# Five of 26 embedding lookups moved from gathers to one-hot matmuls, gathers issued back to back, set-up reordered

## The diff under test

Fields are reordered so that the five tables of 1000 rows take positions 0 to 3 and 13. Each of these tables lies on chip (`small`) as eight chunks of 128 rows, side by side. TensorE spreads the low seven bits of the ids over the partitions, VectorE compares them with the partition number (`onehot`), and for every tile one matmul per field fetches eight candidate rows, of which VectorE keeps that of the right chunk (multiply by `chosen`, then a sum over chunks). The other 21 fields are still gathered, with no waits between the gathers. ScalarE now writes `diag`. The transposes of the low 13 weights into `v0` and half of VectorE's additions to `folded` come after or inside the moments of tile 0. The input DMAs are issued in another order, and the PSUM banks are shared out anew.

```diff
-PARTS = [(0, 13, COL_A), (13, 23, COL_B), (23, 26, COL_B + 10)]
-PAUSES = (5, 9, 13, 18, 23, 26)
+ORDER = [2, 6, 7, 9, 0, 1, 3, 4, 5, 8, 10, 11, 12, 16, 13, 14, 15, 17, 18, 19, 20, 21, 22, 23, 24, 25]
+PARTS = [(0, 13, COL_A, 4), (13, 23, COL_B, 14), (23, 26, COL_B + 10, 23)]
+SMALL = [0, 1, 2, 3, 13]
+PICKS = [(0, 2), (2, 4), (4, 5)]
+CHUNKS = 8
+CROWS = P
+CBITS = 7
+CWIDTH = CHUNKS * EMB
+NEEDS = [2, 3, 3]
...
-RING = [0, 1, 2, 3, 4, 5, 7]
+RING = [0, 1, 2, 3, 4, 5]
...
-                for part, (f0, f1, _) in enumerate(PARTS):
-                    for f in range(f0, f1):
-                        if f in PAUSES and f > f0:
-                            pool.wait_ge(s_got[t][part], 16 * (f - f0))
+                for part, (_, f1, _, g0) in enumerate(PARTS):
+                    for f in range(g0, f1):
                         pool.indirect_dma_start(
                             rows[t][:, f, :], None, tables[f],
                             bass.IndirectOffsetOnAxis(ap=idx[:, t, f:f + 1], axis=0)).then_inc(s_got[t][part], 16)
-                    if f1 in PAUSES:
-                        pool.wait_ge(s_got[t][part], 16 * (f1 - f0))
...
+            def broadcast():
+                pe.wait_ge(s_place, 1)
+                for e in range(len(SMALL)):
+                    nc.tensor.matmul(bank[RING[e]][:], with_dims(ident[0:len(SMALL), e:e + 1], (0, P)), placef[:],
+                                     start=True, stop=True).then_inc(s_bc, 1)
+
+            def look_up(t, picks):
+                for pick in picks:
+                    e0, e1 = PICKS[pick]
+                    b, col = ARRIVE[t > 0][pick]
+                    if t == 0 and pick == 2:
+                        pe.wait_ge(s_pick, 1)
+                    for e in range(e0, e1):
+                        c = col + (e - e0) * CWIDTH
+                        mm = nc.tensor.matmul(bank[b][:, c:c + CWIDTH], onehot[:, e, t * P:(t + 1) * P], small[:, e, :],
+                                              start=True, stop=True)
+                    mm.then_inc(s_em, 1)
...
             def moments(t):
                 pe.wait_ge(s_pa, t + 1)
+                pe.wait_ge(s_diag, (t + 1) * len(PARTS))
+                pe.wait_ge(s_pick, (t + 1) * len(PICKS))
...
-            for q in range(len(SETUP)):
+            broadcast()
+            for q in range(DONE["fold"]):
                 make(q)
-            pe.wait_ge(s_sf, len(SETUP))
+            pe.wait_ge(s_oh, len(SMALL))
+            pe.wait_ge(s_small, 16)
+            look_up(0, (0, 1, 2))
+            for q in range(DONE["fold"], DONE["v1"]):
+                make(q)
+            pe.wait_ge(s_sf, DONE["v1"])
             pe.wait_ge(s_pad, 1)
-            pe.wait_ge(s_vec, 32)
-            pe.wait_ge(s_wt, 48)
             for t in range(TILES):
                 moments(t)
+                if t < TILES - 1:
+                    pe.wait_ge(s_e0, t * STEPS + 3)
+                    pe.wait_ge(s_eg, t * STEPS + 3)
+                    look_up(t + 1, (0, 1))
                 if t:
                     layer2(t - 1)
                 pe.wait_ge(s_e0, t * STEPS + STEPS)
+                if t < TILES - 1:
+                    look_up(t + 1, (2,))
+                if t == 0:
+                    pe.wait_ge(s_eg, STEPS)
+                    pe.wait_ge(s_pick, 2 * len(PICKS))
+                    for q in range(DONE["v1"], len(SETUP)):
+                        make(q)
+                    pe.wait_ge(s_sf, len(SETUP))
+                    pe.wait_ge(s_vec, 32)
+                    pe.wait_ge(s_wt, 48)
                 z2_low()
...
+            def spread(t, part):
+                f0, f1, col, _ = PARTS[part]
+                act.wait_ge(s_turn[part], t + 1)
+                for r in range(QUADS):
+                    ins = nc.scalar.activation(diag[:, :, f0:f1, r], prod[:, :, col:col + f1 - f0], ACT.Identity,
+                                               scale=quad[:, r:r + 1])
+                ins.then_inc(s_diag, 1)
...
             for t in range(TILES):
                 evict(t)
...
+                if t < TILES - 1:
+                    spread(t + 1, 0)
                 act.wait_ge(s_z2, t + 1)
...
                 relu1(t)
+                if t < TILES - 1:
+                    spread(t + 1, 1)
+                    spread(t + 1, 2)
...
+            for e in range(len(SMALL)):
+                dve.wait_ge(s_bc, e + 1)
+                nc.vector.tensor_scalar(onehot[:, e, :], bank[RING[e]][:], placef_of[:, 0:1], None,
+                                        ALU.is_equal).then_inc(s_oh, 1)
...
+            for c in range(CHUNKS):
+                nc.vector.tensor_scalar(chosen[:, :, 0:4, c], partf[:, :, 0:4], float(c), None, ALU.is_equal)
+                ins = nc.vector.tensor_scalar(chosen[:, :, 4, c], partf[:, :, HALF], float(c), None, ALU.is_equal)
...
+            def pick(t):
...
+                    nc.vector.tensor_tensor(
+                        picked[:, 0:n, :, :],
+                        bank[b][:, col:col + n * CWIDTH].rearrange("p (f c k) -> p f c k", f=n, k=EMB),
+                        with_dims(chosen[:, t, e0, 0:1], (CHUNKS, n), (1, CHUNKS), (0, EMB)), ALU.mult).then_inc(s_pick, 1)
+                    dve.wait_ge(s_pick, t * len(PICKS) + i + 1)
+                    nc.vector.tensor_reduce(rows[t][:, SMALL[e0]:SMALL[e0] + n, :],
+                                            picked[:, 0:n, :, :].rearrange("p f c k -> p f k c"), mybir.AxisListType.X,
+                                            ALU.add).then_inc(s_sum, 1)
...
-                for r in range(QUADS):
-                    nc.vector.tensor_scalar(diag[:, :, f0:f1, r], prod[:, :, col:col + n], quad[:, r:r + 1], None, ALU.mult)
...
+            pick(0)
...
             half_a(0)
+            half_b(0)
             dve.wait_ge(s_sf, DONE["ctB"])
             cross = cross_b(folded, ct[1])
             add(cross, 0, False)
+            bands(0, 0, 2)
             add(cross, 1, True)
-            half_b(0)
-            bands(0)
+            bands(0, 2, STEPS)
             for t in range(1, TILES):
+                pick(t)
                 half_a(t)
                 half_b(t)
                 bands(t)
```

## The program it belongs to

```python
e = jnp.stack([tbl_0[ids[:, 0]], ..., tbl_25[ids[:, 25]]], axis=1)   # 512 samples x 26 fields x 32, float32
def _cin_layer(x_prev, x0, W, b):
    return jnp.einsum('bik,bjk,hij->bhk', x_prev, x0, W) + b[None, :, None]
x1 = _cin_layer(e, e, W1, b1)                  # 128 maps
x2 = _cin_layer(x1, e, W2, b2)                 # 128 maps
z = jnp.sum(jnp.concatenate([x1, x2], axis=1), axis=-1)
h = jnp.concatenate([z, dense_ctx], axis=1)    # 256 + 16
h = jnp.maximum(h @ W_top1 + b_top1, 0.0)      # 512
h = jnp.maximum(h @ W_top2 + b_top2, 0.0)      # 256
y = h @ W_top3
```

## The kernel as it stood

| | before |
|---|---|
| time, median of 3 runs | 220.05 us (219.54 to 223.38) |
| profiled execution: time, span | 219.79 us, 218.1 us |
| TensorE busy | 152.8 us (70%), x1193 |
| VectorE busy | 97.0 us (44%), x341 |
| ScalarE busy | 56.9 us (26%), x156 |
| GpSimd busy | 110.1 us (50%), x110 |
| mean granted TensorE clock | 0.836 |
| chain that ended last | POOL 40%, DMA 28%, issue 15%, PE 15% |

### Its profile

How to read it: one execution, slowest core, us unless ns; L and a number is a source line. 1 busy time by engine, 2 the same in 40 slices (tenths; PEclk the granted TensorE clock), 3 DMA queues, 4 the chain that set the end, 5 groups by cost and what they waited for, 6 DMA issues and landing times.

```text
span 218.1 us, 3081 instructions
## 1 busy us (share of the span) xinstructions
PE 152.8 (70%) x1193; PEld 146.9 (67%) x1193; DVE 97.0 (44%) x341; ACT 56.9 (26%) x156; POOL 110.1 (50%) x110
## 2 busy tenths in 40 slices
PE   7779948050699696008999970099999403999995
PEld 7679947040699695008999960099999303999994
DVE  3400899934923391246226804443366046431000
ACT  2036638030035302000454020006611200355013
POOL 5535576855755575556655665556655750000000
PEclk9979996755589999655899996559999955899999
DMA  5960000000000000001000000000000100000000
GB/s 174 391 199 12 14 6 9 3 12 9 12 12 11 14 11 12 9 9 12 14 10 12 12 9 9 9 12 14 10 11 12 12 9 3 3 0 0 3 0 0
DMA packets 5216, 5.97 MB, mean 27 GB/s; under 512 B 2225, under 2 KB 4401, under 8 KB 5202
## 3 DMA queue, kind: packets, MB, share of 16 engines
q0 software_dynamic: 3328, 1.71, 5.8%
q1 hardware_dynamic: 1410, 2.52, 3.5%
q10 hardware_dynamic: 464, 1.54, 1.9%
HBM read 5.77 MB, written 0.00 MB: 26 GB/s over the span
## 4 chain that ended last, share of the span: by engine, by line
POOL 40%; DMA 28%; issue 15%; PE 15%; DVE 1%; ACT 0%; POOLq 0%
POOL rows L204 40%; DMA rows<-in_tbl_dram,idx 27%; PE bank L259 4%; PE bank L260 2%; PE bank L305 2%; PE bank L266 1%; PE bank L270 1%; PE bank L273 1%; DMA idx<-in_ids_dram 1%; PE bank L312 1%; PE bank L292 0%; PE bank L290 0%; PE bank L295 0%; PE bank L279 0%; DVE diag L466 0%
## 5 line engine op out<-in xcount | busy, mean ns | idle before, releaser
L204 POOL DMA_INDIRECT rows<-in_tbl_dram,idx x104 | 109.4, 1052 | 69.4 <-DMA rows<-in_tbl_dram,idx 43.4
L259 PE MATMUL bank<-diag,prod 128*128 128x108 f32 x256 | 58.3, 329 | 45.7 <-DVE prod L630 45.7
L259 PEld LDWEIGHTS bank<-diag,prod 128*128 128x128 f32 x256 | 45.5, 223 | 46.6 <-issue 46.6
L260 PE MATMUL bank<-diag,prod 128*77 128x64 f32 x256 | 40.8, 245 | 0.0
L260 PEld LDWEIGHTS bank<-diag,prod 128*77 128x77 f32 x256 | 36.0, 170 | 0.0
L380 ACT COPY t<-bank 55x256 f32<-55x256 f32 (+2 forms) x48 | 14.1, 294 | 82.8 <-PE bank L260 82.5
L493 DVE COPY t<-bank 13x128 f32<-13x128 f32 (+1 forms) x64 | 16.8, 263 | 35.4 <-PE bank L260 34.8
L458 DVE STREAM_TRANSPOSE prod<-rows 128x416 f32<-128x416 f32 (+2 forms) x12 | 7.9, 658 | 48.4 <-DMA rows<-in_tbl_dram,idx 48.4
L466 DVE TENSOR_SCALAR diag<-prod,quad 128x416 f32<-128x416 f32 (+2 forms) x48 | 17.0, 485 | 0.0
L388 ACT COPY t<-bank 128x432 f32<-128x432 f32 x32 | 14.8, 514 | 0.0
L630 DVE TENSOR_TENSOR prod<-bank,prod 128x364 f32<-128x364 f32 x32 | 14.5, 527 | 0.0
(11 more groups left out here) (55 smaller groups left out, 162.5 us busy)
## 6 DMA issues: line engine op xcount, KB each, us to landing
rows<-in_tbl_dram,idx POOLq DMA_INDIRECT x104, 2.4
wt<-in_W_top_dram SPq DMA_DIRECT2D x2, 512.0 KB, 10.6
w2t<-in_w2t_dram ACTq DMA_DIRECT2D x1, 832.0 KB, 6.5
w2t<-in_w2t_dram SPq DMA_DIRECT2D x1, 832.0 KB, 9.7
w1t<-in_w1t_dram ACTq DMA_DIRECT2D x1, 640.0 KB, 8.3
w1p<-in_w1p_dram SPq DMA_DIRECT2D x1, 521.0 KB, 6.3
idx<-in_ids_dram SPq DMA_DIRECT2D x1, 39.0 KB, 8.1
dctx<-in_dctx_dram ACTq DMA_DIRECT2D x1, 32.0 KB, 8.0
```

Source lines behind the costliest of these rows:

```text
L204: pool.indirect_dma_start(rows[t][:, f, :], None, tables[f], bass.IndirectOffsetOnAxis(ap=idx[:, t, f:f + 1], axis=0)).then_inc(s_got[t][p ...
L259: nc.tensor.matmul(m0[:, a0:a0 + JW * QUADS], prod[:, G, 0:P], mov, start=True, stop=True)
L260: mm = nc.tensor.matmul(m1[0:M1, a1:a1 + J1 * QUADS], prod[:, G, P:P + M1], mov[:, JLOW * QUADS:], start=True, stop=True)
```

## Forecast, written ahead of the run

It took TensorE with its hand-overs as the bound once gathers left the path: 48 us to the first moments plus 139 us for four tiles and deferred transposes, 187 us of span, 189 us of time, range 179 to 199 us.

## Measured

Run time went down by 7.8%.

The changed kernel takes 203.8 us (median of 10 runs) against 220.05 us: ratio 0.9216, 95% interval 0.9174 to 0.9257. It is faster, but by 16 to 17 us where 31 us was forecast, and it lies outside the range of 179 to 199 us.

What follows compares the result with a forecast made beforehand.

Steps and rivals of the forecast that it cites:

- the hand-over: Between tiles: ScalarE spreads parts 1 and 2 only after relu1, idling TensorE about 4.5 us a tile.
- a short last step: Before tile 0's moments: ScalarE's spread of the last part closes the start, which ends at about 48 us.
- Gathers off the path: GpSimd: 84 unpaused gathers, 1.25 us apart plus about 12 us of stretching, land near 120 us; TensorE takes the path.
- The way in which it was to end slower: Gathers: unpaused beside a denser VectorE, they spread to 2.2 us each and more, giving 224 us; chance of slower 0.01.
- some 43 us: Kernel before, gathers: 26 gathers and six pauses make this time a tile.
- the sum: Whole kernel: 48 us to the first moments plus 139 us for the tiles, 187 us of span, 189 us of time.
- The first moments at 48 us: Start of tile 0: folds, lookups, picks, additions, products and ScalarE's last spread end at about 48 us, against 56.5 before.
- The forecast's terms for TensorE and VectorE: Start: folds to near 22 us, lookups 2.5, picks 3, additions 4.25 and 5.44, products without `diag` about 10 us.
- The idling between tiles: Each tile: about 4.5 us, because ScalarE spreads parts 1 and 2 only after relu1.
- The additions to the folded weights: VectorE, tile 0: the second cross additions, 5.83 us, hide behind the moments.
- The moments at 12.3 us in every tile: TensorE: moments take 12.3 us in one tile at the full clock, and also in the last tile.
- Forecast by stages: 48 us start, three tiles of 34 us, a last of 12.3 + 20 us, 5 us for tile 0's deferred transposes.

## Review

### Why the prediction had the direction right and the size wrong

**The main cause.** The kernel before was paced by its gathers, and the change ends that. What sets the end now is TensorE's chain with a hand-over from ScalarE in every tile, which gives back more than half of the possible gain. Both halves were measured alone. Taking only the pauses out of the kernel before made it 185.65 us instead of 220 us. Giving only the writing of `diag` back to VectorE in the changed kernel made it 182.35 us instead of some 203 us. So ending the gathers' pace is worth some 34 us, and ScalarE's `diag` costs 21 us.

**The steps that failed.** The forecast had seen the hand-over and priced its wait rightly. It failed in what stands around it: it took the moments at the full clock behind every wait (12.3 us a tile; measured 14.1 to 15.4 us), and it had ScalarE's `diag` of the first tile as a short last step (first moments at 48 us; measured 54.2 us). The stages below are read from the trace of the changed kernel with the pauses between its gathers put back, a run of 202.4 us, whose tiles run as those of the changed kernel.

**Gathers off the path: right.** The forecast had the last gather land near 120 us; in the changed kernel the last was issued at 112.7 us and landed some 2.4 us later. Gathers issued back to back hardly stretched: the mean busy time was 1017 ns against 1052 ns before, 974 ns with the pauses put back, and 1072 ns with 104 unpaused ones in the kernel before. The way in which it was to end slower, 2.2 us and more from one gather to the next, did not appear. The kernel before took 44.7 us a tile by the rows that the forecast names, (109.4 + 69.4) / 4, and not some 43 us; nothing in the sum hangs on it.

**What bought it.** The prediction did not ask which of the two parts, fewer gathers or no pauses, ends the gathers' pace. At the pace that the changed kernel has, either does. With its pauses put back it took 202.4 and 203.3 us, as without pauses (202.3 to 203.9 us): 21 gathers and their pauses take 36.2 us a tile (81.8 us busy and 63.0 us idle over four tiles), TensorE 35 to 39 us, and the last rows landed 9 us before VectorE took them up. With `diag` on VectorE a tile is down to 30 us and the last rows are wanted at 146.0 us. By these rows the pauses would then delay the end by an estimated 2 us, which was not run. And with the pauses gone, all the rest of the change, with `diag` on VectorE, was worth 3 us more (182.35 against 185.65 us): the on-chip lookups, their matmuls and the reordered set-up together. What the lookups alone are worth among these wasn't separated.

**The first moments at 48 us: wrong by 6 us.** They came at 54.2 us. The forecast's terms for TensorE and VectorE add up to 47.2 us, and VectorE did begin its last products at 47.2 us, but by errors that cancel: folds, lookups and picks ended at 30.0 us and not at 27.5, and up to there only 7.6 us of products were needed where about 10 were forecast. What was missed is that ScalarE takes its work in program order: its twelve `diag` instructions stood behind its copies of the transposed weights, began at 46.7 us and took 7.1 us, not the short spread of one last part. With `diag` on VectorE the first moments came at 52.5 us, since VectorE then has the `diag` to write before its last products.

**The idling between tiles: right.** 4.5 us was forecast from ScalarE's spreading the last two parts of `diag` only after its relu1; each of the three waits was 4.31 us, with ScalarE busy for 4.2 us of it. The additions to the folded weights that were to hide behind the moments of tile 0 did so too.

**The moments at 12.3 us in every tile: wrong, and the larger term.** The sum took the full clock for all four tiles, though it had itself put a wait before each. Behind each wait the granted clock of the moments was 0.80 to 0.88 in the mean; groups at their start ran 0.74 us apart at a granted clock of 0.50, the others 0.385 us apart at 1.00, which are 1.2 and 2.4 GHz. The moments of the four tiles took 14.6, 15.4, 14.1 and 15.3 us, together 10.3 us over 4 x 12.3, and 8.0 us of that in tiles 1 to 3. With the waits before tiles 1 to 3 filled by matmuls whose result is not used, the moments there ran at 1.00 in 12.5 us, and the kernel took 195.9 us, 7 us less. The Trainium skill's page "TensorE: Matmul & The Clock Gate", section "HAM oscillation — how this bites in real kernels", describes this: a wait inside a kernel can send TensorE back to half rate, and the next burst starts cold. The traces agree with that at every one of the three waits of 4.31 us.

**The sum, repaired.** Forecast by stages: 48, then 39, 34, 34 and 32 us, 187 us of span. Measured: 54.2, then 39.2, 36.6, 35.3 and 35.4 us, 200.7 us. Of the 13.7 us between them 6.2 us are the start and 7.5 us the tiles. In the tiles the moments are 10.3 us longer and other terms some 3 us shorter. That tile 0 with its deferred transposes came out at 39 us is luck: its moments took 14.6 us, but the forecast had counted for it a layer 2 (1.84 us) that it does not have.

**What undoing it recovers.** Against that trace the kernel with `diag` on VectorE (span 180.6 us) starts its first moments 1.7 us earlier, and its four tiles take 35.2, 30.1, 30.2 and 32.6 us, which is 4.0, 6.5, 5.1 and 2.8 us less. The first three of these savings hold a wait of 4.3 us that shrank to at most 0.8 us; the rest is mostly the clock that is kept. VectorE had the room: in the changed kernel it was busy for 105.5 of 206.2 us and stood still, waiting for moments, for 63.6 us.

### What to carry to other kernels

When a bottleneck is taken away, list for each tile what the next engine in line must wait for, and in which order the engine that provides it works through its queue: here a balancing step, moved to the engine that looked idle, went behind that engine's last work of the tile and became the new pace. Count a wait of TensorE of some 4 us twice, once for its length and once for the half clock behind it. And where two parts of a change both remove the same limit, try each alone: deleting GpSimd's waits from the kernel before came within 3.3 us of the best that was measured with the lookups.

### What the runs showed of the hardware that was not expected

Writing the same strided `diag` block of 128x416 took 1030 ns on ScalarE (16 instructions in the changed kernel) and 592 ns on VectorE (16 in the kernel before), 1.7 times as long; 128x320 took 850 against 498 ns. The twelve instructions of a tile, which overlap a little, kept ScalarE busy for 7.3 us (29.1 us for all 48) and VectorE for 4.3 us (17.0 us for all 48). The Trainium skill's page "Trainium Architecture — The Big Picture", section "The five engines, in one table", says that VectorE does simple arithmetic up to about 3 times as fast per element; the traces agree with the direction; the factor here is 1.7.

A wait of 4.31 us cost 1.6 to 2.9 us more in the moments behind it (14.1 to 15.4 us against 12.5 us with the wait filled), so some half of its own length again; waits of 0.8 us left the clock at 1.00. In between the outcome varied: the wait of 2.9 us in tile 0 left the 26 weight matmuls behind it at the full clock in one execution (3.17 us, with the pauses put back) and at half in another (5.91 us, with the waits filled). A wait of that length has no fixed price.
